# GpSimd adds seven of the eight gated halves to x at the end of block 1, and returned rows are added at other items

### What does this kernel compute?

```python
def _L1_ffn_ref(x, gate_w, w1, w2, w3, sw1, sw2, sw3):
    ...
    y0 = _mlp(xf, sw1, sw2, sw3).astype(jnp.float32)      # the shared expert
    def step(y, ws):
        e1, e2, e3, we = ws
        out = _mlp(xf, e1, e2, e3).astype(jnp.float32)
        return (y + out * we[:, None], None)              # we: weight of the two chosen experts, else 0
    y, _ = jax.lax.scan(step, y0, (w1, w2, w3, dw.T))
    return y.astype(x.dtype).reshape(B, S, D)
...
x = x + s * g
xn = _layernorm(x, axis=-1)
s = _L1_attn_ref(xn, ...)
g = _silu(_L1_ffn_ref(xn, ...))
x = x + s * g
return x
```

### Which lines change?

- The addition to `x` of halves 0 to 6 in block 1 is issued on GpSimd, behind its scatters; VectorE keeps the multiplication by `s_`, and the addition of half 7, which has a semaphore of its own.
- `add_returned` of halves 2 to 5 moves from after items 8, 9, 10, 11 to after items 7, 8, 9, 10; within an item it now follows the multiplication. ScalarE's gate of halves 2, 3 and 4 moves from after items 9, 10, 11 to after 8, 9, 10.
- TensorE adds the second rows of chunk 1 ahead of item 6's low down product in place of item 5's, and VectorE's `add_returned` of halves 2 and 3 waits for that product.
- After the last item, VectorE adds the returned rows of halves 6 and 7 first, then multiplies halves 5, 6 and 7.
- The second load of `x`, in block 0, counts on the semaphores of the first load in place of one of its own; VectorE waits for each of them. Those hunks are left out here.

```diff
@@ -633,7 +632,10 @@
 
             ov = out.rearrange("(n t p) d -> n p t d", p=P, t=2)
             for n in range(NTOK // 2):
-                sp.wait_ge(x_done, half(1, n + 1))
+                if n == NTOK // 2 - 1:
+                    sp.wait_ge(last_x_done, 1)
+                else:
+                    sp.wait_ge(x_done, half(1, n + 1))
                 sp.dma_start(ov[n], x[:, 2 * n:2 * n + 2, :]).then_inc(s_out, 16)
             sp.wait_ge(s_out, 16 * NTOK // 2)
 
@@ -785,6 +787,11 @@
                                         out_offset=bass.IndirectOffsetOnAxis(ap=returns_to[:, j:j + 1], axis=0),
                                         in_=ys1[:, j % YRING, :], in_offset=None).then_inc(returned[j % YRING], 16)
 
+            for n in range(NTOK // 2 - 1):
+                tiles = slice(2 * n, 2 * n + 2)
+                pool.wait_ge(gated, half(1, n + 1))
+                pool.tensor_tensor(x[:, tiles, :], x[:, tiles, :], xn[:, tiles, :], ALU.add).then_inc(x_done, 1)
+
...
         def _(pe):
@@ -995,7 +1002,9 @@
 
             def shared_down_low(L, k):
                 c, n = k // SHARED[L], k % SHARED[L]
-                if L and c and n == SHARED[L] - 1:
+                if L and k == SHARED[1] * 2:
+                    add_second_results(1)
+                if L and c >= 2 and n == SHARED[L] - 1:
                     add_second_results(c)
                 pe.wait_ge(s_hl, item(L, k + 1))
                 for t in range(TPC):
@@ -1798,7 +1807,7 @@
 
                 if k == 6:
                     high_x(1, 3)
-                for n, after_item in enumerate((6, 7, 9, 10, 11)):
+                for n, after_item in enumerate((6, 7, 8, 9, 10)):
                     if k == after_item:
                         gate(1, n)
 
@@ -2128,16 +2137,23 @@
                     dve.wait_ge(first_added, NTOK + n + 1)
                     shared_sum, row = xn[:, tiles, :], 1
                 else:
-                    dve.wait_ge(s_down, item(1, SHARED[1] * (c + 1)))
+                    dve.wait_ge(s_down, item(1, SHARED[1] * (c + 1) + (c == 1)))
                     shared_sum, row = PS[4 + 2 * (c % 2) + n % 2][:].rearrange("p (t d) -> p t d", t=2), 0
                 dve.tensor_tensor(xn[:, tiles, :], shared_sum, rets1[:, tiles, row, :], ALU.add).then_inc(combined, 1)
 
-            def update_x(L, n):
+            def gated_values(L, n):
                 tiles = slice(2 * n, 2 * n + 2)
                 dve.wait_ge(gate_set, half(L, n + 1))
                 dve.tensor_tensor(xn[:, tiles, :], xn[:, tiles, :], s_[:, tiles, :], ALU.mult).then_inc(gated, 1)
+
+            def add_gated(L, n, done):
+                tiles = slice(2 * n, 2 * n + 2)
                 dve.wait_ge(gated, half(L, n + 1))
-                dve.tensor_tensor(x[:, tiles, :], x[:, tiles, :], xn[:, tiles, :], ALU.add).then_inc(x_done, 1)
+                dve.tensor_tensor(x[:, tiles, :], x[:, tiles, :], xn[:, tiles, :], ALU.add).then_inc(done, 1)
+
+            def update_x(L, n):
+                gated_values(L, n)
+                add_gated(L, n, x_done)
 
             def read_logits(c):
                 dve.wait_ge(lg_ps, chunk(1, c + 1))
@@ -2226,7 +2242,8 @@
                         combine(TPC * (c - 1) + 2 * (n - 1) + t)
                 if n in (3, 4):
                     if c == 1 and n == 3:
-                        dve.wait_ge(s_x2, 16 * NCH)
+                        for n in range(NCH):
+                            dve.wait_ge(s_x[n], 32)
                     update_x(0, 2 * (c - 1) + n - 3)
                 if n == 4 and c < NCH - 1:
                     sums(1, c - 1, front1)
@@ -2391,19 +2408,19 @@
                     low_x(1, 3)
                     add_returned(1)
                 if k == 7:
-                    update_x(1, 0)
+                    gated_values(1, 0)
+                    add_returned(2)
                 if k == 8:
-                    add_returned(2)
-                    update_x(1, 1)
+                    gated_values(1, 1)
+                    add_returned(3)
                 if k == 9:
-                    add_returned(3)
-                    update_x(1, 2)
+                    gated_values(1, 2)
+                    add_returned(4)
                 if k == 10:
-                    update_x(1, 3)
-                    add_returned(4)
+                    gated_values(1, 3)
+                    add_returned(5)
                 if k == 11:
-                    add_returned(5)
-                    update_x(1, 4)
+                    gated_values(1, 4)
 
             def product(k):
                 dve.wait_ge(s_silu, item(1, k + 1))
@@ -2433,11 +2450,11 @@
             result(1, NSEQ - 1, tail_bank(NSEQ - 1, 1), r1[:])
             experts(1, early_x)
             shared(1, (1, 2, 3), chunk_results)
-            update_x(1, 5)
             add_returned(6)
             add_returned(7)
-            update_x(1, 6)
-            update_x(1, 7)
+            for n in range(5, 8):
+                gated_values(1, n)
+            add_gated(1, 7, last_x_done)
 
 
 # ---- launch: the host lays the arrays out; its constants follow from the shapes alone
```

More of the change, by code:

```diff
@@ L359, in two_block_kernel @@
         s_x = [sem(f"x_landed_{c}") for c in range(NCH)]
-        s_x2 = sem("x_again_landed")
         s_cf = sem("float_constants_landed")
@@ L388, in two_block_kernel @@
         first_added, combined, gate_set = sem("first_expert_added"), sem("combined"), sem("gate")
-        gated, x_done = sem("gated"), sem("x_done")
+        gated, x_done, last_x_done = sem("gated"), sem("x_done"), sem("last_x_done")
         s_ps, s_sb = both("s_ps"), both("s_sb")
@@ L551, in _ @@
             for c in range(NCH):
-                load_x(c, s_x2)
+                load_x(c, s_x[c])
             def store_parts(i, kind):
```

### What does the profiler show before the change?

How to read it: one execution, slowest core, us unless ns; L and a number is a source line. 1 busy time by engine, 2 the same in 40 slices (tenths; PEclk the granted TensorE clock), 3 DMA queues, 4 the chain that set the end, 5 groups by cost and what they waited for, 6 DMA issues and landing times.

```text
span 656.1 us, 12752 instructions
## 1 busy us (share of the span) xinstructions
PE 592.1 (90%) x4138; PEld 467.5 (71%) x4138; DVE 436.4 (67%) x1205; ACT 309.7 (47%) x701; POOL 183.1 (28%) x201
## 2 busy tenths in 40 slices
PE   4989998899999999989867887999999989999994
PEld 4958887899998888778644554666666657887563
DVE  6286657677665365675778476765565379999587
ACT  2224324466664433443235543355435557777542
POOL 0027650120005551500124020244451005666300
PEclk9999999999999999999987989999999999999998
DMA  8904481744424991135418223663879305564362
GB/s 318 324 19 130 144 243 51 258 122 123 135 76 116 277 295 38 58 117 116 88 50 228 51 50 106 154 162 124 217 169 234 85 2 154 171 185 147 129 217 97
DMA packets 83338, 94.77 MB, mean 144 GB/s; under 512 B 18431, under 2 KB 75858, under 8 KB 81458
## 3 DMA queue, kind: packets, MB, share of 16 engines
q1 hardware_dynamic: 69866, 68.83, 38.2%
q0 software_dynamic: 6864, 18.79, 8.6%
q10 hardware_dynamic: 6544, 6.34, 3.7%
HBM read 52.23 MB, written 41.57 MB: 143 GB/s over the span
## 4 chain that ended last, share of the span: by engine, by line
PE 67%; DVE 18%; DMA 6%; issue 4%; ACT 2%; SPq 1%; ACTq 1%; POOL 0%; DVEq 0%; POOLq 0%
PE bank L966 11%; PE bank L1055 9%; PE bank L1098 5%; PE bank L1155 4%; PE bank L798 4%; PE bank L986 3%; PE bank L891 3%; PE bank L1069 2%; PE bank L843 2%; PE bank L1236 2%; DVE mneg L2179 2%; PE bank L1002 2%; PE bank L1191 2%; PE bank L1218 2%; PE bank L829 2%
## 5 line engine op out<-in xcount | busy, mean ns | idle before, releaser
L2179 DVE TENSOR_REDUCE mneg<-bank 128x2 f32<-128x512 f32 (+1 forms) x96 | 62.5, 685 | 30.9 <-PE bank L1193 30.5
L784 POOL DMA_INDIRECT results_by_token<-ys,logits x47 | 46.3, 985 | 75.3 <-DVE logits L2072 71.4
L713 POOL DMA_INDIRECT rets<-results,slot_of x32 | 34.1, 1066 | 102.6 <-DMA results<-ys 63.3
L2035 DVE TENSOR_TENSOR hf<-bank,sg 128x512 f32<-128x512 f32 x33 | 22.7, 689 | 45.0 <-PE bank L966 45.0
L664 POOL DMA_INDIRECT slots<-xn,slot_of x32 | 35.1, 1098 | 60.0 <-DVE slot_of L1938 42.9
L681 POOL DMA_INDIRECT slots<-gu,slot_of x32 | 31.0, 970 | 71.5 <-DVE gu L1912 32.9
L1191 PE MATMUL bank<-KS,QS 99*128 99x256 bf16 (+1 forms) x256 | 36.7, 251 | 14.2 <-DVE mneg L2179 10.9
L1549 ACT ACTIVATE gs<-bank 128x176 f32<-128x176 f32 x86 | 27.3, 318 | 41.7 <-PE bank L1055 41.7
L1518 ACT ACTIVATE sg<-bank 128x512 f32<-128x512 f32 x33 | 19.8, 599 | 57.1 <-PE bank L966 57.1
L1660 ACT ACTIVATE exps_first_keys<-bank 128x512 f32<-128x512 f32 x64 | 34.9, 597 | 23.9 <-PE bank L1220 23.8
L2082 DVE TENSOR_TENSOR hs<-bank,gs 128x176 f32<-128x176 f32 x86 | 28.9, 336 | 18.8 <-ACT gs L1549 18.8
(11 more groups left out here) (246 smaller groups left out, 1681.8 us busy)
## 6 DMA issues: line engine op xcount, KB each, us to landing
projection_parts<-parts SPq DMA_DIRECT2D x8, 768.0 KB, 4.5
QS<-projection_parts SPq DMA_DIRECT2D x16, 384.0 KB
KS<-projection_parts SPq DMA_DIRECT2D x16, 384.0 KB
slots<-zrow ACTq DMA_DIRECT2D x1, 6063.0 KB, 30.3
xn<-slots SPq DMA_DIRECT2D x47, 129.0 KB, 2.1
slots<-zrow SPq DMA_DIRECT2D x1, 4992.0 KB, 19.4
xn<-slots SPq DMA_DIRECT2D x39, 128.0 KB, 2.4
results<-ys SPq DMA_DIRECT2D x39, 128.0 KB, 1.7
```

The source lines that it names most:

```text
L713: pool.indirect_dma_start(out=rets[0][:, t % RETS, r, :], out_offset=None, in_=results_dram, in_offset=bass.IndirectOffsetOnAxis(ap=at, ax ...
L784: pool.indirect_dma_start(out=returned_dram, out_offset=bass.IndirectOffsetOnAxis(ap=returns_to[:, j:j + 1], axis=0), in_=ys1[:, j % YRING ...
L2179: dve.tensor_reduce(mneg[:, qt, first:first + 2 * heads - 1:2], PS[6 + p % 2][:].rearrange("p (n k) -> p n k", n=heads), AX.X, ALU.max, ne ...
```

### How long did it take before?

| what | value |
|---|---|
| time, median of 3 executions | 659.03 us (657.75 to 660.84) |
| the profiled execution, its own time | 657.81 us |
| span of the profiled execution | 656.1 us |
| busy share of the span: TensorE / VectorE / ScalarE / GpSimd | 90% / 67% / 47% / 28% |
| last GpSimd instruction, a scatter of expert rows | starts at 615.54 us |
| last TensorE matmul starts | 646.3 us |
| last VectorE instruction starts | 652.8 us |
| 648.0 to 653.5 us: VectorE busy / TensorE busy | 5.29 of 5.50 us / 0 |

### Did it help?

Slower: a run takes 0.56% more time than it did.

| | time, median | ratio to before, 95% interval |
|---|---|---|
| before | 658.71 us (22 executions) | |
| changed | 661.83 us (22 executions) | 1.0056 [1.0038, 1.0074] |

The account below looks back on a forecast made before the run. The prediction took the end of block 1 as bound first by TensorE, then by VectorE and the last store. It summed 1.6 us saved on TensorE, 1.6 behind it, 0.2 given back: 3.0 saved, 656.0 us, range 654.5 to 658.2.

Parts of the forecast that it names:

- TensorE's two waits: End of block 1: waits at 627.03 for chunk 1's returned rows and at 639.75 for half 3's addition; removing both saves 1.6 us.
- the first wait: TensorE waits 0.98 us at 627.03 for the returned rows of chunk 1; removing this was put at 1.3 us gained.
- the second: At 639.75 TensorE's high down product waits for VectorE's addition of half 3; removing this was put at 0.3 us more.
- VectorE's six operations behind TensorE: After TensorE's last group: two additions, three multiplications, one last addition, 0.60 us each beyond the first, ending at 649.4 us.
- GpSimd's addition of half 6, and not VectorE, decides when the last store goes out: Kernel's tail: half 6 done on GpSimd at 649.9, VectorE at 649.4; last stores issued by about 650.3, not 653.5.
- A GpSimd addition takes 1.19 us: Kernel's tail: the addition of half 5 starts at 647.5; at 1.19 us per addition, half 6 is done at 649.9.
- The last store's landing sets the end: End of kernel: 2.6 us after the last store's issue, as before, plus 0.2 us because two stores arrive together.
- The strongest way to the other side: Tail: GpSimd and VectorE, sharing SBUF, stretch each other up to twofold; 660.1 us. Slower by over 0.5% had chance 0.04.

### Why was the prediction wrong?

The forecast was 656.0 us, 3.0 us less than before; the kernel took 661.8, 3.1 more. At the end of the kernel each engine's queue has a drain as its last instruction, and behind the last of these drains come the semaphores by which the engines wait for one another. **The main cause is GpSimd's closing drain: giving GpSimd work at the very end moved that drain from a place where nobody waited for it (it ended at 625.6 us) to the end of the kernel (659.1 us), 6.2 us after all stores had landed.** Adding one 0.10 us GpSimd instruction at the end of the otherwise unchanged kernel cost 6.4 us; an extra drain right behind GpSimd's scatters, in the changed kernel, took the ratio to the kernel before from 1.0056 to 0.9987 (the median from 661.8 to 657.3 us).

Point by point:

- *TensorE's two waits go, and its last group comes 1.6 us sooner.* Right. Counted from the first VectorE product of this stage (the shared expert's items) it came 1.64 us sooner, and 1.65 with the additions given back to VectorE. Of that the first wait gave about 1.2 us and the second 0.45, where 1.3 and 0.3 were put down.
- *VectorE's six operations behind TensorE take 3.8 us.* Mis-sized. From 644.70 to 650.52 they took 5.8. The multiplication that began at 647.10 inside a GpSimd addition took 1.75 us in place of 0.68, the last addition 1.63 in place of 0.69. With the same order and the additions on VectorE each of these operations took 0.68 or 0.69.
- *GpSimd's addition of half 6, and not VectorE, decides when the last store goes out.* Missed by a little: GpSimd was done at 649.98 and VectorE, with half 7, at 650.52; the last store was issued at 650.55.
- *A GpSimd addition takes 1.19 us.* Nearly right alone (1.27 to 1.29), low for the two at the end, which together took 3.31 where 2.4 was put down. With the steps above, the last store was issued about 1.2 us later behind TensorE's last group than forecast (6.8 us, not 5.6), and the tail from that group to landed stores shrank by 0.3 us, not by 1.4.
- *The last store's landing sets the end.* **This step failed.** The forecast put 2.6 us between the last store's issue and the end, as in the kernel before (2.2 us until the stores were seen landed and 0.4 of closing), and 0.2 more for two stores together; a wait for GpSimd's closing drain it put at nothing. The landing took 2.4 us, as estimated, but from the last store's issue to the end went 8.9 us, not 2.8. The stores had landed at 652.9, and all engines then waited for GpSimd, whose drain ended at 659.1. Up to the landed stores the stage had gained about 2 us in the profile; then came this wait of 6.2 us.
- *The strongest way to the other side is that GpSimd and VectorE hold each other up.* That does happen, and most of the tail's 1.1 us beyond the forecast fits it: the operations that took longer all overlapped one of the other engine. It is not what made the kernel slower: with the same stalls and an extra drain placed early, the kernel took 657.3 us, beside 658.05 for the kernel before on that chip. That this kernel is faster than the one before is not shown (the 95% interval of their ratio is 0.9960 to 1.0014).

The trace before had both halves of the answer: the drain of 10.5 us on GpSimd's queue at 615.1, and the closing semaphores that wait for all engines. Busy time did not show it, since a drain is not counted as busy, and nobody waited for it then. The rows that the forecast rested on were all of engines that compute and of the stores' queue.

Only argued, not shown: what GpSimd does in the 9.1 us. The runs tie the cost to the first drain behind GpSimd's scatters; its work up to there holds 143 indirect DMAs, 47 of them the scatters of block 1's expert rows, and other operations too, so that the DMAs are the reason is inferred. Whether it grows with their number, and whether a kernel whose GpSimd computes much but issues no DMA would pay it, was not tried.

### What carries over to other kernels?

Before work is moved to an engine that had finished early, look at what that engine still has to do at the end: its closing drain moves with its last instruction, or even its last wait. On GpSimd behind its scatters that drain ended 9.1 us after the last addition here, so either let it finish at least that long before the last store lands, or put a drain into its idle time behind the last DMA, as the run with the early drain did (657.3 us in place of 661.8). And price an addition on GpSimd together with the VectorE operations that it overlaps: with seven of eight additions moved and the drain out of the way, the kernel was no faster than with all on VectorE (657.3 against 657.0 us).

### What did the runs show of the hardware?

- A GpSimd drain ended 9.1 to 9.2 us after its last instruction in five cases (unseen at 625.6 twice and at 625.3, and at the end of the kernel at 659.1 and 664.2); behind a bare wait it ended at 662.2, 9.1 us after the queue reached it and 9.3 after the awaited operation. It ended 0.1 us after the last instruction where a drain had already been passed since the scatters, and so did the opening drain (0.19 us long) ahead of all DMAs. The closing drains of the other engines took 0.007 to 1.7 us, their opening ones 0.007 to 0.010. The Trainium skill, "VectorE: DVE Perf Modes", section "The DRAIN you can't avoid", puts the drains that the runtime adds in preamble and postamble at about 12 ns on all five engines. The drains here are recorded under lines of the kernel: the opening ones of 7 to 10 ns are of that size, GpSimd's two and most closing ones are longer, and for this kernel the measurement decides.
- VectorE operations that read two SBUF tensors took longer inside a GpSimd addition: the low part that began at 642.24, inside the addition from 641.80 to 643.09, took 1.40 us in place of 0.68 and ended 0.55 us after it. The operation at 641.64 that reads PSUM and SBUF overlapped the same addition and kept its 0.69 us. The Trainium skill, "SBUF — State Buffer", section "SBUF: two separate sides", says that VectorE and GpSimd share a port pair as an exclusive lock, which a VectorE operation with two SBUF inputs takes as well, against a GpSimd operation that reads SBUF; the trace agrees in these operations.
- The view of waits can name the wrong engine at the closing barrier. Here it put 6.2 us down to TensorE's queue, which had finished its matmuls at about 644.6; the start and length of each queue's drain told the true one.
